# Early keys, a reordered prologue and constant matmuls at the seams of a two-layer cross-attention kernel

### What is the reference?

```python
def reference(x, ctx_512, g_xattn, g_ffn, ...):
    def _L0_xattn_ref(q, k, v, Wq, bq, Wk, bk, Wv, bv, Wo, bo):
        HEADS = 16
        D_K = D_MODEL // HEADS                        # 128 // 16
        qh = (q @ Wq + bq).reshape(B, LQ, HEADS, D_K).transpose(0, 2, 1, 3)
        kh = (k @ Wk + bk).reshape(B, LKV, HEADS, D_K).transpose(0, 2, 1, 3)
        vh = (v @ Wv + bv).reshape(B, LKV, HEADS, D_K).transpose(0, 2, 1, 3)
        attn = jax.nn.softmax(jnp.einsum('bhqd,bhkd->bhqk', qh, kh) / np.sqrt(D_K), axis=-1)
        out = jnp.einsum('bhqk,bhkd->bhqd', attn, vh)
        return out.transpose(0, 2, 1, 3).reshape(B, LQ, D_MODEL) @ Wo + bo

    def _L0_ffn_ref(x, W_router, b_router, W1, b1, W2, b2):     # 8 experts, top 2, D_FF = 512
        top_vals, top_idx = jax.lax.top_k(flat_x @ W_router + b_router, TOP_K)
        ...
        for e in range(NUM_EXPERTS):
            h = jax.nn.relu(flat_x @ W1[e] + b1[e])
            y = h @ W2[e] + b2[e]
            final_output = final_output + y * w[:, None]
        ...
    # _L1_xattn_ref: the same attention without biases; _L1_ffn_ref: product-key experts
    x = x + jnp.tanh(g_xattn[0]) * _L0_xattn_ref(_layernorm(x), ctx_512, ctx_512, ...)
    x = x + jnp.tanh(g_ffn[0]) * _L0_ffn_ref(_layernorm(x), ...)
    x = x + jnp.tanh(g_xattn[1]) * _L1_xattn_ref(_layernorm(x), ctx_512, ...)
    x = x + jnp.tanh(g_ffn[1]) * _L1_ffn_ref(_layernorm(x), ...)
    return x
```

### What was edited?

Layer 1's first keys (`keys_first`) and value rows are made as soon as the last expert block is evicted, and evicted by ScalarE on their own; GpSimd builds the first `Kbd` behind the first two fetches. The scores of the first tile stand ahead of the second tile's `pre`. In VectorE's prologue of layer 1 the third tile's `combine` and normalisation stand among the first tile's maxima and shifts, and in ScalarE's the first exponential stands ahead of the second tile's query evictions. `busy` now reads only `ones` and writes another bank; `busy(10)` stands ahead of layer 1's first `pre`, two `busy(2)` in layer 0's prologue, `busy_low(2)` ahead of the matmul that makes the gather order, and `busy_low(4)` ahead of the first expert block. The semaphore `el_ready` is merged into `tab_moved`. In layer 0's prologue `v_rest` stands one `shift` earlier.

```diff
--- before.py
+++ after.py
@@ -414,7 +414,7 @@
 
             "statsr_ready mvr_ready vepsr_ready rstdr_ready xr_ready turned xrt_evac lg_done lg_copied top_found topi_found "
             "topf_ready oh_ready ohs_ready rank_done rank_read slot_weighed slot_summed slot_ints slot_parts slots_ready "
-            "hot_ready hot_late tab_done tab_added tab_moved within_ready offs_ready el_ready routed "
+            "hot_ready hot_late tab_done tab_added tab_moved within_ready offs_ready routed keys_ahead "
 
             "xg_turned xt_made w1_copied hid_low hid_done relu_low relu_high y_done y_evac half_added combined "
 
@@ -603,7 +603,10 @@
             def kbd(tile, l):
 
                 g = tile + l * TILES
-                pool.wait_ge(s["xk_evac"], g.t + 1)
+                if g.t == TILES:
+                    pool.wait_ge(s["keys_ahead"], 1)
+                else:
+                    pool.wait_ge(s["xk_evac"], g.t + 1)
                 later(pool, s["s_done"], (g.t - 1) * NS)
                 nc.gpsimd.tensor_tensor(Kbd[tile.par][:], KT[tile.par][:, None, :].to_broadcast([D, QH, LK]),
                                         hmask[:, :, None].to_broadcast([D, QH, LK]), ALU.mult).then_inc(s["kbd_ready"], 1)
@@ -653,16 +656,22 @@
                 if l == 1:
                     fetch(0)
                     fetch(1)
+                    kbd(Tile(0, 0), l)
                 ln_rstd(Tile(0, 0), l)
                 if l == 0:
                     pool.wait_ge(s["first_loaded"], 16 * N_FIRST)
                 else:
                     fetch(2)
-                for t in range(2):
-                    ln_rstd(Tile((t + 1) // 2, (t + 1) % 2), l)
-                    kbd(Tile(0, t), l)
-                    if l == 1:
-                        fetch(t + 3)
+                if l == 0:
+                    for t in range(2):
+                        ln_rstd(Tile((t + 1) // 2, (t + 1) % 2), l)
+                        kbd(Tile(0, t), l)
+                else:
+                    ln_rstd(Tile(0, 1), l)
+                    fetch(3)
+                    kbd(Tile(0, 1), l)
+                    ln_rstd(Tile(1, 0), l)
+                    fetch(4)
                 if l == 0:
                     for i in range(2):
                         cp = nc.gpsimd.tensor_copy(rest_blocks(i, DK, 1), rmask[:].rearrange("p (h c) -> p h c", h=HH)[:, None, :, 0:1]
@@ -756,7 +765,17 @@
                     act.wait_ge(s["pre_done"], g.t + 1)
                     later(act, s["q_done"], g.t - 1)
                     later(act, s["kbd_ready"], g.t - 1)
+                    if g.t == TILES:
+                        nc.scalar.activation(xnT[tile.par], B6[:, 0:P], ACT.Copy).then_inc(s["xk_evac"], 1)
+                        return
                     nc.scalar.activation(XK[tile.par][:], B6[:, 0:P + LK], ACT.Copy).then_inc(s["xk_evac"], 1)
+
+                def keys_evac(tile):
+
+                    g = tile + TILES
+                    act.wait_ge(s["v_proj"], g.t + 1)
+                    act.wait_ge(s["kbd_ready"], g.t - 1)
+                    nc.scalar.activation(KT[tile.par], B6[:, P:P + LK], ACT.Copy).then_inc(s["keys_ahead"], 1)
 
                 def v_evac(tile, l=l):
 
@@ -809,14 +828,23 @@
                                          PTB[b][0:rows, 0:blocks * P].rearrange("p (h n) -> p h n", h=blocks),
                                          ACT.Copy).then_inc(s["pt_evac"], 1)
 
+                if l == 1:
+                    keys_evac(Tile(0, 0))
+                    v_evac(Tile(0, 0))
                 xk_evac(Tile(0, 0))
                 q_evac(Tile(0, 0), 0)
                 q_evac(Tile(0, 0), 1)
                 xk_evac(Tile(0, 1))
-                v_evac(Tile(0, 0))
-                for b in range(NS):
-                    q_evac(Tile(0, 1), b)
-                    exps(Tile(0, 0), b)
+                if l == 0:
+                    v_evac(Tile(0, 0))
+                    for b in range(NS):
+                        q_evac(Tile(0, 1), b)
+                        exps(Tile(0, 0), b)
+                else:
+                    exps(Tile(0, 0), 0)
+                    for b in range(NS):
+                        q_evac(Tile(0, 1), b)
+                    exps(Tile(0, 0), 1)
 
                 def scale_output(layer):
 
@@ -888,7 +916,7 @@
                     table_move(SLOW + 1, id_turned[0:2 * REL, 2, :], S0[0:2 * REL, 0, 2 * P:3 * P]).then_inc(s["tab_moved"], 1)
                     table_move(SLOW + 2, id_turned[0:REL, 3, :], PTB[SLOW % 2][0:REL, 0:P]).then_inc(s["tab_moved"], 1)
                     act.wait_ge(s["routed"], LOGITS)
-                    nc.scalar.activation(el[:], dl[:], ACT.Exp).then_inc(s["el_ready"], 1)
+                    nc.scalar.activation(el[:], dl[:], ACT.Exp).then_inc(s["tab_moved"], 1)
                     table_move(SLOW + 3, id_turned[0:REL, 4, :], PTB[(SLOW + 1) % 2][0:REL, 0:P]).then_inc(s["tab_moved"], 1)
                     act.wait_ge(s["routed"], EXPERT)
                     x_evac(0)
@@ -973,7 +1001,13 @@
             def busy(n):
 
                 for _ in range(n):
-                    nc.tensor.matmul(S1[:, 1, :], ones[:], G[:, 2:4, :].rearrange("p a n -> p (a n)"), start=True, stop=True)
+                    nc.tensor.matmul(PT1[:].rearrange("p (a n) -> p a n", a=4), ones[:], ones[:, None, :].to_broadcast([P, 4, P]),
+                                     start=True, stop=True)
+
+            def busy_low(n):
+
+                for _ in range(n):
+                    nc.tensor.matmul(S1[:, 1, :], ones[:], ones[:, None, :].to_broadcast([P, 4, P]), start=True, stop=True)
 
             pe.wait_ge(s["wva_set"], 2)
             busy(3)
@@ -987,15 +1021,27 @@
                     later(pe, s["q_evac"], QPARTS * g.t)
                     if l == 0:
                         later(pe, s["xrt_evac"], tile.t - 4)
+                    if g.t == TILES:
+                        pe.wait_ge(s["v_rest"], g.t + 1)
+                        nc.tensor.transpose(B6[:, 0:P], xn[tile.par][:], ident[:]).then_inc(s["pre_done"], 1)
+                        return
                     nc.tensor.transpose(B6[:, 0:P], xn[tile.par][:], ident[:])
                     pe.wait_ge(s[f"ctx_loaded{tile.par}"], (g.half + 1) * 16)
                     nc.tensor.matmul(B6[:, P:P + LK], wk[l][:], ctxT[tile.par][:, KM:KM + LK], start=True,
                                      stop=True).then_inc(s["pre_done"], 1)
 
+                def keys_first(tile):
+
+                    g = tile + TILES
+                    pe.wait_ge(s["y_evac"], BLOCKS)
+                    pe.wait_ge(s[f"ctx_loaded{tile.par}"], (g.half + 1) * 16)
+                    nc.tensor.matmul(B6[:, P:P + LK], wk[1][:], ctxT[tile.par][:, KM:KM + LK], start=True, stop=True)
+
                 def value_rows(tile, l=l):
 
                     g = tile + l * TILES
-                    pe.wait_ge(s["q_evac"], QPARTS * (g.t + 1))
+                    if g.t != TILES:
+                        pe.wait_ge(s["q_evac"], QPARTS * (g.t + 1))
                     if l == 0:
                         later(pe, s["xrt_evac"], tile.t - 3)
                     nc.tensor.matmul(V_PS, ctxT[tile.par][:, 0:2 * KM], wva[l][:], start=True, stop=True)
@@ -1075,20 +1121,24 @@
                         pe.wait_ge(s["tanh_set"], 2 + l)
                     nc.tensor.matmul(WO, OTs[:], wo[l][:], start=True, stop=True).then_inc(s["wo_done"], 1)
 
+                if l == 1:
+                    keys_first(Tile(0, 0))
+                    value_rows(Tile(0, 0))
+                    busy(10)
                 pre(Tile(0, 0))
                 if l == 0:
                     busy(1)
                 query(Tile(0, 0))
+                for q in range(QH):
+                    scores(Tile(0, 0), q)
                 if l == 0:
-                    for q in range(QH):
-                        scores(Tile(0, 0), q)
-                value_rows(Tile(0, 0))
+                    value_rows(Tile(0, 0))
                 pre(Tile(0, 1))
-                if l == 1:
-                    for q in range(QH):
-                        scores(Tile(0, 0), q)
+                if l == 0:
+                    busy(2)
                 query(Tile(0, 1))
                 if l == 0:
+                    busy(2)
                     pe.wait_ge(s["ones_set"], 1)
 
                 def turn(t):
@@ -1238,7 +1288,8 @@
                     pe.wait_ge(s["pt_evac"], TILES * NG)
                     for c in range(SLOW, NGROUPS):
                         table(c)
-                    pe.wait_ge(s["tab_moved"], 5)
+                    busy_low(2)
+                    pe.wait_ge(s["tab_moved"], 6)
                     pe.wait_ge(s["routed"], TAKE)
                     for j in range(5):
                         rows = REL * min(3, SLOW - 3 * j) if j < 3 else REL
@@ -1277,6 +1328,7 @@
                         mm.then_inc(s["y_done"], 1)
 
                     pe.wait_ge(s["moe_loaded"], 16 * N_MOE)
+                    busy_low(4)
```

(35 more changed lines are left out.)

### Where does the old version spend its time?

One profiled execution on the slowest core, in us unless ns is written; L12 is line 12 of the kernel. 1 busy time (PEld: TensorE's weight loads), 2 busy tenths in 40 slices (PEclk: granted clock), 3 DMA queues, 4 the chain that ended last, 5 costly groups with the idle time before them and its releaser, 6 DMA issues.

```text
span 707.4 us, 20892 instructions; the slowest of 8 cores (703.8 to 707.4 us)
## 1 busy us (share of the span) xinstructions
PE 624.9 (88%) x6432; PEld 551.7 (78%) x6432; DVE 550.2 (78%) x2111; ACT 435.7 (62%) x1133; POOL 413.9 (59%) x723
## 2 busy tenths in 40 slices
PE   5999999999995399999997499999999999991557
PEld 3888888888884299999996388888888888670456
DVE  3689999899897766666664588898888988469995
ACT  3888888888883144444442288888787878331421
POOL 5334677777788545555550757788788863320714
PEclk9999999999997599999999699999999999996566
DMA  4213122120000022232224212222111110000000
GB/s 89 57 35 95 53 91 74 47 68 24 23 17 16 23 62 69 69 75 70 72 70 39 56 45 76 67 73 76 31 35 30 31 30 5 1 1 0 2 1 16
DMA packets 36095, 32.08 MB, mean 45 GB/s; under 512 B 6944, under 2 KB 29987, under 8 KB 35987
## 3 DMA queue, kind: packets, MB, share of 16 engines
q1 hardware_dynamic: 30672, 21.12, 10.7%
q0 software_dynamic: 4320, 8.86, 5.7%
q10 hardware_dynamic: 995, 0.77, 0.4%
HBM read 23.70 MB, written 7.01 MB: 43 GB/s over the span
## 4 chain that ended last, share of the span: by engine, by line
PE 48%; DVE 12%; issue 3%; DMA 2%; ACT 1%; another core or an unknown queue 1%; POOL 0%; DVEq 0%; ACTq 0%; POOLq 0%
PE S L1021 9%; PE S L1263 9%; PE B L1274 9%; PE B L1060 4%; PE PT L1038 4%; DVE U L2114 2%; DVE i L2001 2%; DMA Xg<-x_rows,order 1%; PE B L1076 1%; PE B L1054 1%; PE PT L1252 1%; PE B L1011 1%; PE B L1001 1%; PE S L1163 1%; PE B L1002 1%
## 5 line engine op out<-in xcount | busy, mean ns | idle before, releaser
L1021 PE MATMUL S<-Kbd,G 128*128 128x308 f32 x512 | 162.4, 441 | 2.8 <-ACT G L778 2.8
L778 ACT ACTIVATE G<-B,bq 32x128 f32<-32x128 f32 x256 | 92.0, 359 | 56.2 <-PE B L1011 51.5
L648 POOL DMA_INDIRECT Xg<-x_rows,order x71 | 72.2, 1017 | 66.0 <-PE PT L1252 59.1
L1519 DVE TENSOR_TENSOR E<-S,mx 128x512 f32<-128x512 f32 (+1 forms) x256 | 108.4, 465 | 0.4
L1021 PEld LDWEIGHTS S<-Kbd,G 128*128 128x128 f32 x512 | 88.2, 192 | 23.9 <-issue 3.5
L1508 DVE TENSOR_REDUCE mx<-S 128x8 f32<-128x616 f32 x128 | 100.0, 781 | 8.7 <-PE S L1021 7.9
L808 ACT ACTIVATE PTs<-PT 128x512 f32<-128x512 f32 (+1 forms) x192 | 93.8, 522 | 6.2 <-PE PT L1038 3.9
L786 ACT ACTIVATE E<-E 128x616 f32<-128x616 f32 x128 | 91.8, 717 | 6.3 <-DVE E L1519 3.3
L619 POOL DMA_INDIRECT YG<-y_rows,slot_i x64 | 63.2, 987 | 31.2 <-DMA y_rows<-ysb 16.5
L1060 PE MATMUL B<-Vbd,PTs 128*64 128x18 f32 x2048 | 79.7, 211 | 0.4 <-ACT PTs L808 0.4
L1038 PE MATMUL PT<-ident,E 128*128 128x128 f32 x512 | 78.0, 274 | 1.4 <-issue 1.1
(11 more groups left out here) (265 smaller groups left out, 1320.9 us busy)
## 6 DMA issues: line engine op xcount, KB each, us to landing
y_rows<-ysb SPq DMA_DIRECT2D x71, 64.0 KB
w<-in_w SPq DMA_DIRECT2D x16, 256.0 KB, 3.3
ctxT<-in_ctxT SPq DMA_DIRECT2D x64, 58.0 KB, 2.1
X<-in_x SPq DMA_DIRECT2D x8, 256.0 KB, 3.1
x_rows<-shared SPq DMA_DIRECT2D x32, 64.0 KB, 1.9
Xg<-x_rows,order POOLq DMA_INDIRECT x71
YG<-y_rows,slot_i POOLq DMA_INDIRECT x64
wqp<-in_wqp SPq DMA_DIRECT2D x4, 256.0 KB
```

The costliest lines, as they stand in the source:

```text
L648: nc.gpsimd.indirect_dma_start(out=Xg[b % NX][:], out_offset=None, in_=x_rows, in_offset=bass.IndirectOffsetOnAxis(ap=order[:, b:b + 1], a ...
L778: cp = nc.scalar.activation(QZ[tile.par][rows, q, :], B6[rows, 0:P], ACT.Identity, bias=bq[l][rows, 0:1])
L1021: mm = nc.tensor.matmul(SB[b][:, q % 2, 0:QH * LK], QZ[tile.par][:, q, :], Kbd[tile.par][:].rearrange("p h k -> p (h k)"), start=True, sto ...
L1519: sub = nc.vector.tensor_tensor(e, sc[:, :, :, k0:k1], mq[:, :, :, None].to_broadcast([P, 2, QH, k1 - k0]), ALU.subtract)
```

### How long did it take before?

| | |
|---|---|
| median of 3 runs | 707.62 us (707.31 to 740.57) |
| the profiled execution, time and span | 709.25 us, 707.4 us |
| spans of the 8 cores | 703.8 to 707.4 us |
| mean granted TensorE clock of the cores | 0.925 to 0.93 |
| TensorE busy | 624.9 us (88%) |
| VectorE, ScalarE, GpSimd busy | 550.2, 435.7, 413.9 us |

### What did the forecast say?

Where the change acts, TensorE was taken as starved, its gaps also halving the granted clock afterwards. Gains of 3.0 (layer seam), 1.2 (start) and 0.8 (expert seam) make 5.0, less 0.4 for overlaps: 703.0 us, range 700.3 to 706.2.

### Did it help?

The kernel needs nearly the same time, 0.34% less.

| | before | after |
|---|---|---|
| median of 20 runs each | 707.45 us | 704.31 us |
| ratio, 95% interval | | 0.9966 [0.9954, 0.9979] |
| spans of the 8 cores, profiled execution | 703.8 to 707.4 us | 699.8 to 701.6 us |
| mean granted TensorE clock of the cores | 0.925 to 0.93 | 0.939 to 0.946 |

What follows compares the result with a forecast made beforehand.

Steps and rivals of the forecast that it cites:

- The layer seam: Last expert block to layer 1's first scores: loop's scores at about 402, 3.4 us earlier, of which 3.0 are left.
- the eight score instructions: Layer 1's first scores, 3.85 us before: at full clock they run near 397.3 to 398.6.
- The mask product ahead of the first normalisation: Layer 1's start: added ahead of the first rstd; with VectorE's queue it cuts the gain from 3.4 to 3.0 us.
- The start: Layer 0's first tiles: 3.4 us of half-clock work becomes 1.7, less 0.4 for overrunning filler, 1.2 gained.
- Fillers between the tiles: Near the kernel's start: they keep the clock up after 17.9, so 3.4 us of half-clock work becomes 1.7.
- The expert seam: Layer 0's attention to its first expert block: net 0.8 us gained if the clock rises by about 240.5.
- Its first half: Expert seam: two half-clock fillers take 3.4 us from 235.9; order matmul and VectorE chain slip by 0.8 us.
- Its second half: Expert seam: first hidden layer and next blocks run at full clock, 2.0 to 2.5 us less until 250.
- Sum: Whole kernel: 3.0 + 1.2 + 0.8 = 5.0 us, less 0.4 for overlaps, giving 703.0 us.
- The sentence for "slower": Expert-seam fillers delay gathers over 2 us and the grant falls at other seams: 710 us; chance of slower 0.02.

### Why was the prediction right in its range and too high in its sum?

The kernel got faster by 2.4 us (ratio 0.9966 [0.9954, 0.9979]; 707.45 to 704.31 us by the medians) because the first tiles of the second layer's attention come through TensorE and VectorE 3.0 us sooner: from the first fetch of expert results to the loop's scores 41.6 us before, 38.6 after. That is the main cause. It takes two things together. With the new order but without the ten constant matmuls the stretch took 43.4 us and the kernel as long as before (ratio 1.000 [0.9978, 1.0022]); with the old order and enough constant matmuls to hold the clock through the first scores it took 41.5 us (ratio 1.0009 [0.9988, 1.003]). Before the change two limits of about equal length ran side by side there: TensorE's scores at half clock, which ended 15.8 us after the first fetch, and VectorE's queue, which normalised the third tile before it looked at the first scores and took the first maximum at 14.4. In the old order with the clock held the scores ended at 13.0 and the maximum still came at 14.4; in the new order without the clock it came at 11.9, when the scores let it; with both it came at 10.4. Taking away either limit alone left the kernel's time where it was. The parts of the new order (early keys, GpSimd's, VectorE's and ScalarE's queues) were not run one by one, so that it is VectorE's queue above all is read from the traces.

Point by point:

- The layer seam (from the last expert block to layer 1's first scores) would give 3.0 us, by full clock from 387 on and by VectorE's and ScalarE's reordered queues: right in size (3.0) and in its mechanism. One part was mis-sized: the eight score instructions were to run from 397.3 to 398.6, 1.3 us, which is what four take at full clock; they took 2.31 us for 3.85. It did no harm, since VectorE sets the pace, as was said. The mask product ahead of the first normalisation costs about 0.3 us: VectorE's two-part combine takes 1.12 us beside it, where it took 0.81.
- The start would give 1.2 us (its own terms, 1.7 less 0.4, add up to 1.3): 0.9 was measured (13.7 to 12.8 us from the first scores to the third tile's), but the reason was wrong, and that the size is near is luck. Fillers between the tiles were to keep the clock; with them left out the clock held as well, on all eight cores, and the stretch took 12.5 us. What shortens it is `v_rest` one place earlier in VectorE's queue, which the prediction did not count: TensorE's wait for it falls from 1.91 to 1.19 us, and the clock then holds. With `v_rest` in its old place cores that kept the clock took 13.2 to 13.3 us, so the clock alone is worth 0.4 us against the 13.7. The fillers themselves cost 0.3 us.
- The expert seam (from layer 0's attention to its first expert block) would give a net 0.8 us: this step failed, and it is the main miss of the sum. Its first half was right: two fillers at half clock hold the order matmul back, and the chain behind it, by 0.9 us (0.8 had been predicted), which is all that the start had won: 227.7 us from the first scores to the order matmul, before and after, and 226.8 without the two. Its second half, 2.0 to 2.5 us back from the first blocks at full clock, was mis-sized: from the order matmul to the third block's hidden layer 12.3 us became 11.7, and two kernels without any filler in this seam took 12.0 and 11.6, so not even this is shown to come of the fillers. The clock does rise, between 239.0 and 240.9 by the core, but TensorE then waits for VectorE's weight copy until about 245.5 and the grant falls again, on seven of the eight cores between 245.8 and 247.3, so that part of the first blocks runs at half clock after all (eight hidden matmuls in 1.72 us and eight output matmuls in 1.92, where about 1.1 is full clock). With the two fillers ahead of the order matmul left out and the four behind it kept, the grant didn't fall again and those 12.3 us became 10.9, so the four do give time back, and the two cost it. Counted from the first scores, the start's gain included, the hidden layer of the 67th of 71 blocks comes 0.6 us earlier with the whole change (361.6 to 361.0), and 1.7 us earlier with the two left out (359.9). In the last five blocks it is lost: from there to the last eviction the kernels took 13.5 to 14.4 us in their medians, and two with the same program there took 13.7 and 14.4. So at the last eviction nothing of it is seen: 147.7 us from the order matmul before, 147.8 after, 147.3 without the six fillers. Why these blocks vary stays open; before and after TensorE waits near 380 for one late gather.
- Sum: 4.6 us predicted, 2.4 by the ratio of the runs. The profiled executions differ more (medians of the cores 4.9 us), partly by half clock near 606 that five cores of before have and one of after; that comes and goes between executions.
- The sentence for "slower" named fillers that only block. In the expert seam that is what the first two do, for 0.9 us and not over 2; at the layer seam the clock held and it didn't apply.

The kernel with the layer seam's part alone (all ten fillers elsewhere left out) took 703.40 us, ratio 0.9933 [0.9908, 0.9957] to before. That it is better than the whole change is likely by the point values and by the 1.3 us that its order matmul is earlier (226.4 us after the first scores for 227.7); the intervals overlap, and it rests on 7 runs, so it isn't settled.

On the clock, the Trainium skill's page "TensorE: Matmul & The Clock Gate", section "HAM oscillation — how this bites in real kernels", says that a wait for data between stretches of work makes TensorE start its next stretch at half rate, and advises to do all the work of a tile before such a wait, so that the clock is kept. This case's traces agree with the first (grant 0.75 in 388 to 392 with TensorE idle, then 3.85 us for scores that take 2.31), and show a limit of keeping the clock: in the old order, keeping the clock moved the kernel by no more than 0.1%, within the interval, as long as another engine's queue was as long.

### What carries over to other kernels?

Where a seam has lost its clock and also has a badly ordered queue on another engine, try both together before throwing either away: alone neither moved the kernel's time measurably here. Put keep-alive matmuls only into waits that are longer than they are, counted at the clock that holds there: here two that took 3.78 us at half clock, until 238.5, stood ahead of work whose input was ready at 237.2, and cost 0.9 us of a serial chain. Look first whether a wait can be shortened by an instruction moved one place, since that can hold the clock for nothing, as `v_rest` did at the start.

### What did the runs show of the hardware?

- A keep-alive matmul of 128x512 float32 on constants costs about 0.87 us at full clock (ten of them, twenty instructions, in 8.75 us), and ten in a row held the grant at 1.00 on all eight cores while TensorE had nothing else to do.
- A clock raised ahead of work can be lost again before the work comes: after fillers until 243.1 and 2.4 us of little work (core 3) the grant fell again near 247, and so on seven of eight cores. Where the fillers ended 0.6 to 1.5 us ahead of the work it held on all eight.
- GpSimd's mask product over 128x308 beside VectorE's combine stretched the combine from 0.81 to 1.12 us, and that of the third tile to 1.21: one of its two parts takes 0.35 us alone, and 0.66 and 0.77 beside the product (core 4). The Trainium skill's page "GPSIMD Engine Reference", section "1. Specifications", says that GpSimd's interfaces to SBUF are shared with VectorE and that VectorE's instructions with two SBUF inputs contend with it; the combine reads two, and the trace agrees.
- The same kernel can lose or keep its clock near 217, 380 and 606 us from one core to the next; stretches should be compared per core and by medians. Even so, two kernels with the same expert program differed by 0.9 us from the order matmul to the last expert eviction (147.8 and 146.9).
